# Rounding x and the first weights to posit(8, 1) in 16 bits with a sticky bit

**Profiler page.** The page is one execution under the profiler, slowest core; times in us unless marked ns, Lnnn a source line. Parts: engine busy times, 40 slices in busy tenths (PEclk is TensorE's granted clock), DMA queues, the critical chain, the costliest instruction groups (busy, mean ns, idle before and its releaser), DMA issues.

```text
span 490.2 us, 16716 instructions; the slowest of 8 cores (487.2 to 490.2 us)
## 1 busy us (share of the span) xinstructions
PE 429.8 (88%) x7624; PEld 164.1 (33%) x7624; DVE 326.9 (67%) x479; ACT 276.2 (56%) x434; POOL 89.8 (18%) x154
## 2 busy tenths in 40 slices
PE   0027589697999999999999999999999999999995
PEld 0002123232334433333343333343334333334451
DVE  3999939599649687686959494949686632233414
ACT  5664685869057492929485656658483626153530
POOL 0001424311160202122120115010411111021010
PEclk9999789898989999999999999999999999999998
DMA  7422211100320505050505022231402020202014
GB/s 187 165 86 88 88 44 46 44 3 1 70 106 22 156 3 174 3 173 3 174 4 147 30 66 109 51 127 40 115 3 87 3 88 3 87 3 88 35 56 172
DMA packets 15622, 36.16 MB, mean 74 GB/s; under 512 B 2240, under 2 KB 3008, under 8 KB 15552
## 3 DMA queue, kind: packets, MB, share of 16 engines
q1 hardware_dynamic: 15552, 35.10, 22.8%
HBM read 18.31 MB, written 16.78 MB: 72 GB/s over the span
## 4 chain that ended last, share of the span: by engine, by line
PE 61%; DVE 25%; issue 6%; ACT 6%; DMA 1%; POOL 1%; ACTq 0%; SPq 0%; DVEq 0%; POOLq 0%
PE psum L316 35%; PE psum L334 24%; DVE t L609 6%; DVE big L558 4%; DVE rnd L562 4%; DVE x_in L560 4%; DVE x_in L546 2%; ACT sgn L417 2%; ACT x_in L418 2%; PE psum L297 2%; DVE exps L549 1%; DVE dist L556 1%; DMA x_in<-in_x 1%; ACT t L463 1%; ACT t L451 1%
## 5 line engine op out<-in xcount | busy, mean ns | idle before, releaser
L316 PE MATMUL psum<-t,w 64*64 64x512 f32 (+1 forms) x2112 | 235.8, 591 | 1.8 <-DVE t L609 1.8
L334 PE MATMUL psum<-t,w 32*32 32x512 f32 (+2 forms) x4224 | 158.1, 615 | 21.5 <-ACT t L451 5.7
L463 ACT ACTIVATE t<-psum,b 128x2048 f32<-128x2048 f32 (+35 forms) x50 | 53.2, 1098 | 156.3 <-PE psum L316 84.5
L316 PEld LDWEIGHTS psum<-t,w 64*64 64x64 f32 x2112 | 77.2, 134 | 157.9 <-issue 150.0
L334 PEld LDWEIGHTS psum<-t,w 32*32 32x32 f32 x4224 | 67.8, 105 | 98.4 <-issue 68.1
L695 POOL TENSOR_SCALAR t<-t,cst 128x4 f32<-128x4 f32 (+2 forms) x100 | 46.9, 497 | 285.6 <-ACT t L463 219.5
L483 ACT ACTIVATE hid<-logs,ml,norm 128x64 f32<-128x64 f32 (+31 forms) x256 | 89.7, 447 | 5.7 <-PE psum L316 5.7
L625 DVE SCALAR_TENSOR_TENSOR o<-psum,b_out,t 128x256 f32<-128x256 f32 (+31 forms) x126 | 51.3, 479 | 29.1 <-PE psum L316 16.8
L609 DVE SCALAR_TENSOR_TENSOR t<-psum,b,t 128x512 f32<-128x512 f32 x64 | 43.6, 743 | 28.4 <-PE psum L334 14.6
L599 DVE TENSOR_SCALAR t<-psum,b 128x1024 f32<-128x1024 f32 (+17 forms) x25 | 22.2, 913 | 50.3 <-PE psum L316 27.9
L546 DVE TENSOR_SCALAR x_in<-x_in 128x1032 f32<-128x1032 f32 (+1 forms) x34 | 23.2, 683 | 39.3 <-ACT x_in L418 39.3
(11 more groups left out here) (41 smaller groups left out, 108.1 us busy)
## 6 DMA issues: line engine op xcount, KB each, us to landing
out<-o SPq DMA_DIRECT2D x64, 256.0 KB, 3.4
x_in<-in_x SPq DMA_DIRECT2D x28, 516.0 KB, 5.4
x_in<-in_x SPq DMA_DIRECT2D x6, 387.0 KB, 6.9
w<-in_w SPq DMA_DIRECT2D x4, 192.0 KB, 6.9
raw<-in_w SPq DMA_DIRECT2D x1, 192.0 KB, 2.5
cst<-in_const SPq DMA_DIRECT2D x1, 130.5 KB, 5.6
scl<-in_scalars SPq DMA_DIRECT2D x1, 1.5 KB, 5.6
ml<-in_mlp SPq DMA_DIRECT2D x1, 1.5 KB, 5.6
```

What stands on the lines that cost most here:

```text
L316: mm = pe.matmul(put[HALF * z:HALF * (z + 1), 2 * band + p, lo:lo + n], big_w[lanes, band, dx], cols(src, lanes, 2 * band + z), start=begi ...
L334: mm = pe.matmul(put[at:at + QUAD, 2 * band + p, lo:lo + n], small_w[lanes, band, dx], cols(src, lanes, 2 * band + z), start=begin and dx ...
L463: a = act.activation(t[l][:, slots, PITCH + at:PITCH + at + m], banks(l, i)[:, slots, off:off + m], ACT.Relu, bias=b[:, l:l + 1])
```

**Timings so far.**

| what | before |
| --- | --- |
| time, median of 3 runs (lowest to highest) | 490.77 us (490.59 to 491.47) |
| profiled execution, span of its slowest core | 490.2 us |
| spans of the 8 cores | 487.2 to 490.2 us |
| busy: TensorE, VectorE, ScalarE, GpSimd | 88%, 67%, 56%, 18% |
| TensorE's first product of layer 0 | at 31.66 us |
| TensorE busy, 40 to 130 us / 130 to 400 us | 75.61 of 90 us / 266.02 of 270 us |
| granted TensorE clock, 40 to 60 / 60 to 170 / 170 to 450 us | 0.84 / 0.91 to 0.94 / 1.00 |
| VectorE busy, 0 to 40 / 130 to 400 us | 31.69 / 165.75 us |
| one operation of L558, L560, L562 (mean of all units) | 1177, 1186, 1186 ns |
| one operation of L546, L549, L568 (mean of all units) | 683, 679, 676 ns |
| TensorE (L316) waiting for the residual L609 | 1.8 us in all |

**Computes.**

```python
# x: (32, 16, 256, 256) float32; every convolution 16 -> 16 channels, 3 x 3, same size
def posit_round(x, n=8, es=1):
    sgn = sign(x); ax = clip(abs(x), 2.0 ** -12, 2.0 ** 12)
    e_tot = floor(log2(ax)); k = floor(e_tot / 2)
    rlen = where(k >= 0, k + 2, -k + 1)            # length of the regime
    fbits = maximum(n - 1 - rlen - es, 0)          # bits left for the fraction
    scale, step = exp2(e_tot), exp2(fbits)
    frac = round((ax / scale - 1) * step) / step   # to even
    return where(x == 0, 0, sgn * clip((1 + frac) * scale, 2.0 ** -12, 2.0 ** 12))

x = conv(posit_round(x), posit_round(W)) + b                  # layer 0
x = conv(relu(conv(x, w1) + b1), w2) + b2 + x                 # layers 1 and 2
nd = log(abs(c * rel) + 1) / (log(abs(c * pos) + 1) + 1e-6)   # layer 3, rel from the lower triangle
out = x + einsum('qkm,mh->qkh', relu(nd[..., None] * W1[0] + b1), W2) + b2
```

**Patch.** The magnitude is no longer kept in 32 bits. ScalarE's Abs reads the upper halves of x as bf16 and writes them to a tile of their own, `mag`, ahead of the sign; it no longer doubles them. VectorE clips and masks this 16-bit tile, takes the minimum of the lower half and 1 (strided, out of x), and ORs that into the last bit of the magnitude. The back works in bf16 throughout, with other constants: a multiply in place of an add and multiply, the sum and the difference in place. The buffer of x is free for the next load after the sign and the minimum, instead of after the difference. The evacuation of the first convolution has a scale of 1.0 instead of 0.25.

```diff
+MBUFS = 3
+LOWEST, HIGHEST = 2.0 ** -12, 2.0 ** 12
+FIRST_REGIME, NO_FRACTION = 130.0 * 128, 134.0 * 128 + 31
...
-        big = sb("big", [P, XMAX], F32)
+        mag = sb("mag", [P, MBUFS, XMAX], BF16)
+        low = sb("low", [P, 2, XMAX], U16)
+        big = sb("big", [P, XMAX], BF16)
...
-        rnd = sb("rnd", [P, XMAX], BF16)
...
+        def half_of(u, e):
+            src, n = unit(u)
+            return src.bitcast(U16).rearrange("p (n e) -> p n e", e=2)[:, 0:n, e]
...
-                    sp.wait_ge(rnd_ready, k - XBUFS + 2)
+                    sp.wait_ge(sticky_ready, k - XBUFS + 2)
+                    sp.wait_ge(sgn_ready, k - XBUFS + 2)
...
             def sign_and_magnitude(u):
                 src, n = unit(u)
+                if u >= MBUFS:
+                    act.wait_ge(q_ready, u - MBUFS + 1)
+                act.activation(mag[:, u % MBUFS, 0:n], half_of(u, 1).bitcast(BF16), ACT.Abs).then_inc(mag_ready, 1)
                 if u >= SBUFS:
                     act.wait_ge(q_ready, u - SBUFS + 1)
                 act.activation(sgn[:, u % SBUFS, 0:n], src[:, 0:n], ACT.Sign).then_inc(sgn_ready, 1)
-                act.activation(src[:, 0:n], src[:, 0:n], ACT.Abs, scale=2.0).then_inc(mag_ready, 1)
...
-                act.activation(chunk_i(0, c), banks_by_row(0, c), ACT.Identity, bias=b[:, 0:1], scale=0.25
+                act.activation(chunk_i(0, c), banks_by_row(0, c), ACT.Identity, bias=b[:, 0:1], scale=1.0
...
             def front(u):
-                src, n = unit(u)
-                m = src[:, 0:n]
+                n = unit(u)[1]
+                m, e, odd = mag[:, u % MBUFS, 0:n], exps[:, u % 2, 0:n], low[:, u % 2, 0:n]
                 dve.wait_ge(mag_ready, u + 1)
-                dve.tensor_scalar(m, m, 2.0 ** -11, 2.0 ** 13, ALU.max, ALU.min).then_inc(clipped, 1)
+                dve.tensor_scalar(m, m, LOWEST, HIGHEST, ALU.max, ALU.min).then_inc(clipped, 1)
                 dve.wait_ge(clipped, u + 1)
-                high = src.bitcast(U16).rearrange("p (n e) -> p n e", e=2)[:, 0:n, 1]
-                dve.tensor_scalar(exps[:, u % 2, 0:n], high, 0x7F80, None, ALU.bitwise_and).then_inc(exps_ready, 1)
+                dve.tensor_scalar(e, m.bitcast(U16), 0x7F80, None, ALU.bitwise_and).then_inc(exps_ready, 1)
+                dve.tensor_scalar(odd, half_of(u, 0), 1.0, None, ALU.min).then_inc(sticky_ready, 1)
+                dve.wait_ge(sticky_ready, u + 1)
+                dve.tensor_tensor(m.bitcast(U16), m.bitcast(U16), odd, ALU.bitwise_or).then_inc(odd_ready, 1)

             def back(u, dst, twice):
...
-                dve.tensor_scalar(f, f, 146.0 * 128, 150.0 * 128 + 96, ALU.add, ALU.min).then_inc(prec_ready, 1)
+                dve.tensor_scalar(f, f, FIRST_REGIME, NO_FRACTION, ALU.add, ALU.min).then_inc(prec_ready, 1)
                 dve.wait_ge(prec_ready, u + 1)
-                dve.scalar_tensor_tensor(g, f.bitcast(BF16), 1.0, e.bitcast(BF16), ALU.add, ALU.mult).then_inc(big_ready, 1)
+                dve.tensor_tensor(g, f.bitcast(BF16), e.bitcast(BF16), ALU.mult).then_inc(big_ready, 1)
                 dve.wait_ge(big_ready, u + 1)
+                dve.wait_ge(odd_ready, u + 1)
                 dve.tensor_tensor(m, m, g, ALU.add).then_inc(tot_ready, 1)
                 dve.wait_ge(tot_ready, u + 1)
-                dve.tensor_tensor(rnd[:, 0:n], m, g, ALU.subtract).then_inc(rnd_ready, 1)
+                dve.tensor_tensor(m, m, g, ALU.subtract).then_inc(rnd_ready, 1)
...
-                a, c = rnd[:, 0:n], sgn[:, u % SBUFS, 0:n]
+                a, c = m, sgn[:, u % SBUFS, 0:n]
...
-            pool.memset(middle[:], -63.75 * 128).then_inc(middle_ready, 1)
+            pool.memset(middle[:], -63.25 * 128).then_inc(middle_ready, 1)
```

More of the change, by code:

```diff
@@ L159, in build_program @@
         clipped = sem("clipped")
+        sticky_ready = sem("sticky_ready")
+        odd_ready = sem("odd_ready")
         exps_ready = sem("exps_ready")
@@ L553, in back @@
-                m, e, f, g = src[:, 0:n], exps[:, u % 2, 0:n], dist[:, u % 2, 0:n], big[:, 0:n]
+                n = unit(u)[1]
+                m, e, f, g = mag[:, u % MBUFS, 0:n], exps[:, u % 2, 0:n], dist[:, u % 2, 0:n], big[:, 0:n]
                 dve.wait_ge(dist_ready, u + 1)
-                dve.tensor_scalar(f, f, 146.0 * 128, 150.0 * 128 + 96, ALU.add, ALU.min).then_inc(prec_ready, 1)
+                dve.tensor_scalar(f, f, FIRST_REGIME, NO_FRACTION, ALU.add, ALU.min).then_inc(prec_ready, 1)
```

**Outcome.** The edit saved 3.0% of the run time.

| what | before | after |
| --- | --- | --- |
| time, median of 4 runs each (lowest to highest) | 491.03 us (490.59 to 491.47) | 476.22 us (475.99 to 476.53) |
| ratio, 95% interval | | 0.9696 (0.9682 to 0.9709) |
| profiled execution, span of its slowest core | 490.2 us (core 7) | 474.6 us (core 4) |
| spans of the 8 cores | 487.2 to 490.2 us | 470.5 to 474.6 us |
| VectorE busy | 326.9 us | 303.7 us |

The kernel became 14.8 us (3.0%) faster. The first product with `hid` (the hidden layer of layer 3) is a landmark that each trace has: it ends TensorE's first, uneven stretch.

The account below looks back on a forecast made before the run. It took TensorE to bound the kernel from about 115 us on and VectorE's rounding of x before that. Gains of 3.5 at the start, 2.5 up to 115 us and 2.5 at the residual sum to 8.5: 482.3 us, range 476.5 to 488.0.

Parts of the forecast that it names:

- the waits for the residual: After 115 us, residual L609 comes late behind a rounding, 2.2 and 1.8 us; a shorter rounding hides 2.5 of 4.0.
- The prices: VectorE at 774 columns: 16-bit multiply and OR 0.56 us, strided minimum 0.57, packed clip or mask 0.36.
- The start: First evacuation of the first convolution, behind ScalarE's distance at 34.28 us: 3.5 us earlier, TensorE's first long stretch with it.
- Making the magnitude ahead of the sign: ScalarE's order, up to the distance at 34.28 us: 0.85 us of the 3.5 us won there.
- The waits from 40 to 130 us: Three rounded halves on the chain between 60 and 115 us, each about 1 us shorter: 2.5 of a 4.2 us wait won.
- the rest of TensorE's span stays: TensorE's span outside the three summed gains: unchanged, 0 us.
- The rival that the forecast priced: OR at 0.97 us, GpSimd's copies and masks held up: start gains only 1.5, copies lose 2.5, 492 us; slower had 0.04.

Follow-up runs that it names:

- the first filling: Kernel before, with 12 zero-weight products ahead of the mask's wait and 24 adding zero in the second band's wait: 495.88 us, ratio 1.0007.

**Why the prediction had the direction, but too small a sum.**

The change made the kernel 14.8 us faster (491.03 to 476.22 us, ratio 0.9696). The forecast was 482.3 us, 8.5 us faster, with a range down to 476.5; the time fell just below it. What TensorE waits for carries the gain: between the profiled executions its idle time fell by 9.7 us (3.5 before 40 us, 2.5 between 40 and 130 us, 4.0 from 130 to 440 us, less 0.3 at the end), and its busy time for the same products by 5.8 us, because its clock was lower less often. The main cause is the shorter rounding on VectorE (326.9 to 303.7 us busy). TensorE came 8.6 us earlier to its first product with the hidden values of layer 3, which ends its uneven first stretch; with a second 16-bit multiply of 0.56 to 0.70 us put into the first 13 units, which gives VectorE about its old price per half (the change took 0.66 us off each of 35), 3.7 of these were gone. Of the other 4.9, by an estimate from the rows, about 2.5 are the clock and 1.5 the waits for the evacuation and the second band, which stayed shorter than before the change. Put into the later units, it brought back 0.0 to 1.5 us per core (mean 0.7) of the waits for the residual, so that VectorE's total price explains only a part of these. Making the sign ahead of the magnitude again cost 0.4 us at that product and brought no wait for the residual back.

- The prices were right. The forecast took a 16-bit operation of two tensors at 0.56 us for 774 columns and one of a tensor and a constant at 0.36 us; the OR, the multiply, the sum and the difference measured 0.56 us, the mask 0.37 us, the strided minimum 0.56 us. The Trainium skill, "VectorE: DVE Perf Modes", section "The perf-mode tier table (the rule you actually need)", says of 16-bit operands in SBUF that two inputs run at twice, one input at four times the basic rate. The trace agrees in the order: 560 and 365 ns are 1.7 and 2.6 times shorter than the 967 ns of the operation that wrote 32 bits, which would be twice and four times if about 0.15 us of each were fixed, an estimate from these three times.
- The start was nearly right: 3.5 us forecast; the distance that releases the first evacuation started 3.24 us earlier (3.1 on the mean of the cores), the halo copies behind it took 0.28 us less, and TensorE's idle time before 40 us fell by 3.5 us. Making the magnitude ahead of the sign, a term of 0.85 us in that sum, was worth 0.5 us at that distance when it was undone.
- The waits from 40 to 130 us came out at the size forecast, 2.5 us, but by luck. The forecast took all of it from the evacuation that waited 4.2 us; that wait fell by 1.0 us only, to 3.2. At its longer place it fell by 0.6 us, about what the clip and the mask ahead of it became shorter (0.69 and 0.70 us to 0.42 and 0.43). Two waits that the forecast had not counted gave the rest: the one for a mask (2.0 to 1.5) and the one for the second band's banks (2.5 to 1.4).
- The waits for the residual were mis-sized: of 4.0 us the forecast took 2.5 as won; all 4.0 went, and TensorE is busy for every microsecond between 130 and 440 us.
- The step that failed was a missing term: the forecast said that the rest of TensorE's span stays, and so carried its granted clock over unchanged, although it stood in the profile at 0.84 to 0.94 up to 170 us. In its place the busy time for the same products fell by 5.8 us. Before the change TensorE ran at 1.2 GHz for 3.4 us behind a wait of 2.0 us for a mask and again behind one of 2.5 us for the second band's banks; after it these waits last 1.5 and 1.4 us, and the clock stays at 2.4 GHz behind both. (Behind the wait for the mask it fell on five of the eight cores before, behind that for the second band on all eight; after, behind neither on any.) In the kernel before, with these two waits alone filled with products that add nothing, the clock stayed up in both places and the time fell from 491.25 to 489.05 us (ratio 0.9952, interval 0.9932 to 0.9973). So 2.2 (1.3 to 3.3 by the interval) of the 6.3 us that the forecast fell short are shown to be this clock, and 1.5 are the residual; how the other 2.6 divide is not shown.
- That a shorter wait keeps the clock up is shown at one place only. Behind the second band's wait the clock fell on none of 24 cores when it lasted 1.4 us, on one of eight at 1.7 us, on three of eight at 2.1 us (one multiply of 0.70 us more ahead of it) and on all eight at 2.5 us. But behind the mask's wait of 1.9 to 2.5 us, with the second multiply in the first 13 units, it fell on none of eight, and before the change the core with the longest of these, 2.8 us, kept it. What else decides, no run here shows.
- Of the clock's 5.8 us in the two profiled executions about 2.8 lie elsewhere: before, the four cores of one die had 15 us at a granted clock of 0.81 (15 us times 0.19 is 2.8), and the other cores stretches of 3.7 to 5.3 us; neither profile of the changed kernel has such a stretch. The Trainium skill, "TensorE: Matmul & The Clock Gate", section "Part 1: The HAM clock gate (the "warmup" mystery)", tells of a peak-current limit that takes a whole die to 13/16 of the clock and holds it there while the load lasts. The traces agree with the level (0.81). They do not agree that it is held, since the clock was back at 1.00 after at most 15 us with TensorE busy throughout, nor that a die is its unit: with the sign made first again, cores 4 and 5 had five such stretches and cores 6 and 7 of the same die one. Whether the medians owe anything to it is open, as another chip gave the same gain (491.25 to 476.52 us, ratio 0.9695) from a kernel before whose mean clock there was 0.981, against 0.976 in the profile with these stretches. Whether the change itself keeps them away is open too: on a third chip, where the kernel before takes 495.93 us, three variants of the changed kernel had them for 15 to 76 us on a core.
- The rival that the forecast priced, shorter VectorE operations that hold up GpSimd, went the other way: the halo copies took 1.74 instead of 2.02 us, and the two masks ahead of the wait of 1.5 us took 0.66 instead of 1.20 us. Before, a multiply of VectorE with two inputs ran beside these masks; after, VectorE was idle there. With the second multiply in the first 13 units VectorE's two-input operations ran beside them again, and the masks took 1.06 to 1.69 us on the eight cores; in the 32 core traces where none did (the changed kernel twice, with the second multiply in the later units, and with the sign first) they took 0.66 or 0.67. The Trainium skill, "GPSIMD Engine Reference", section "Specifications", says that GpSimd shares its SBUF interfaces with VectorE and contends with VectorE's two-input operations; the trace agrees with these numbers.

**What to carry to other kernels.**

When a change shortens the waits of the engine that sets the time, add up three things: the waits that shrink, those that vanish, and what the engine's clock does behind each of them; a wait of 2.0 or 2.5 us that drops to 1.5 saved here more by the clock (2.2 us for the two) than by the wait itself (1.6 us). The length of a wait alone did not decide the clock behind it, so look at the granted clock behind each wait on all cores. Price a 16-bit rewrite by rows of the same width that already run in 16 bits, and follow the saving into each stage, since TensorE's idle time here fell by 3.5 us at the start, by 2.5 us behind it and by 4.0 us in the steady stretch. Compare variants within one chip and by a landmark of the trace ahead of the disturbed stretches where the clock differs from chip to chip.

**What was not expected of the hardware.**

- A granted clock of 0.81 came and went with TensorE fully busy, in the same stretches on neighbouring cores (0 and 1, 2 and 3, 4 and 5, 6 and 7): one to four stretches on a core in the profile of the kernel before, and up to eleven in those of variants on the chip where that kernel takes 495.93 us. On cores 4 to 7 each lasted 15.1 or 15.2 us, on cores 0 to 3 from 3.3 to 7.5 us.
- Two masks on GpSimd took 0.66 or 0.67 us in each of 32 core traces with no two-input operation of VectorE beside them, and 1.06 to 1.95 us on the cores where a 16-bit or 32-bit operation of VectorE with two inputs ran beside them (the kernel before, and with the second multiply in the first 13 units).
- The trace keeps two records for each f32 product: 12 products of 64 x 384 show as x24 and took 2.17 us. So a row of x32 in 3.67 us is 16 products, and reading it as 32 halves the price of one; the first filling was mis-sized by this.
